# Edge-feature product moved into the second SAGE stage, and the attention's division moved behind the turn to edge rows

## What was changed

The edge product leaves `attention` and runs in `sage`, one group per step: a load, four transposes and a product on TensorE, two copies on ScalarE, a store. Its result goes to a tensor of its own, which the last gather reads. In `attention` the unnormalised exponentials are turned to edge rows as soon as they exist (`over`), between the last two scans' TensorE work. Behind the last scan the denominators, set to zero where the exponential is zero, are turned by a sum over relations (`heads`), and the division is made on the turned rows of 128x112 elements (`divide`).

```diff
+class EdgeProduct:
+
...
+    def load(self, sp):
+        def stage(g, h, b):
+            need(sp, self.turned, g - 1)
+            if not (isinstance(g, int) and g == self.full):
+                sp.dma_start(self.rows[b][:, :, :].rearrange("p j a -> p (j a)"),
+                             self.edge_attr[bass.ds(g * W, W), :].rearrange("(p j) a -> p (j a)", j=G)
+                             ).then_inc(self.row_in[b], 16)
...
+    def store(self, sp):
+        def stage(g, h, b):
+            sp.wait_ge(self.taken, g + 1)
+            sp.dma_start(self.k.edge_part[bass.ds(g * W, W), :].rearrange("(p j) d -> p (j d)", j=G),
+                         self.out[b][:, :]).then_inc(self.stored[b], 16)
+        return stage
...
+    def turn(self, pe):
+        def stage(g, h, b):
...
+                pe.wait_ge(self.row_in[b], (h + 1) * 16)
+                rows = self.rows[b]
+            need(pe, self.copied, g)
+            for j in range(G):
+                last = self.nc.tensor.transpose(self.turn_bank[0:self.A, j * T:(j + 1) * T], rows[:, j, :],
+                                                self.k.ident[:, :])
+            last.then_inc(self.turned, 1)
+        return stage
+
+    def copy(self, act):
+        def stage(g, h, b):
+            need(act, self.multiplied, g - 1)
+            act.wait_ge(self.turned, g + 1)
+            self.nc.scalar.activation(self.turned_rows[b][:, :], self.turn_bank[0:self.A, :],
+                                      ACT.Copy).then_inc(self.copied, 1)
+        return stage
+
+    def product(self, pe):
+        def stage(g, h, b):
+            pe.wait_ge(self.copied, g + 1)
+            need(pe, self.taken, g)
+            multiply_rows(self.nc, self.bank, self.turned_rows[b], self.k.we[:, :], self.multiplied)
+        return stage
+
+    def take(self, act):
+        def stage(g, h, b):
+            if not (isinstance(h, int) and h <= 0):
+                act.wait_ge(self.stored[b], h * 16)
+            act.wait_ge(self.multiplied, g + 1)
+            self.nc.scalar.activation(self.out[b][:, :], self.bank[:, :], ACT.Copy).then_inc(self.taken, 1)
+        return stage
+
+
+def sage(kit, k, edge_attr, E):
...
-        B = [ctx.enter_context(nc.psum_tensor(f"{name}_bank{i}", [T, 512], F32)) for i in range(4)]
+        B = [ctx.enter_context(nc.psum_tensor(f"{name}_bank{i}", [T, 512], F32)) for i in range(6)]
+        edges = EdgeProduct(kit, k, ctx, edge_attr, E, B[4], B[5])
         src_g = Gather(kit, ctx, f"{name}_src", k.srcp_i, k.tab[0], XS)
...
-                steps(sp, k.NG, LAG, lambda at: rounds(at, [(0, load), (3, load_x), (LAG, store)]))
+                steps(sp, k.NG, LAG, lambda at: rounds(at, [(0, load), (0, edges.load(sp)), (3, load_x), (4, edges.store(sp)), (LAG, store)]))
+                edges.finish(sp)
...
                     multiply_rows(nc, B[2], AG[b], k.wl2[:, :], a_mul)
 
-                steps(pe, k.NG, LAG, lambda at: rounds(at, [(2, turn_s), (1, turn_d), (3, mul_a), (2, mul_b)]))
+                steps(pe, k.NG, LAG, lambda at: rounds(at, [
+                    (2, turn_s), (1, turn_d), (2, edges.product(pe)), (3, mul_a), (1, edges.turn(pe)), (2, mul_b)]))
...
 
                 steps(act, k.NG, LAG, lambda at: rounds(at, [
-                    (5, lambda g, h, b: ln.root(act, k.eps[:, 0:1], g, b)), (2, copy_base), (1, copy_own), (3, relu),
+                    (5, lambda g, h, b: ln.root(act, k.eps[:, 0:1], g, b)), (2, edges.take(act)), (1, edges.copy(act)),
+                    (2, copy_base), (1, copy_own), (3, relu),
...
-class EdgeProduct:
...
-def attention(kit, k, M, edge_attr, E):
+def attention(kit, k, M):
...
-        edges = EdgeProduct(kit, k, ctx, edge_attr, E, psum[2:4], psum[4:6])
-        AHEAD, BESIDE, LAST = (9, 4, 6), (7, 6), 2
...
         with nc.Block() as block:
-            @block.sync
-            def _(sp):
-                edges.store(sp)
-
...
-                nc.gpsimd.memset(edges.last_rows[:, :, :], 0.0).then_inc(edges.clear, 1)
+                nc.gpsimd.tensor_tensor(heads[:, :, :], k.head_sel[:, 0, :, :], k.head_sel[:, 1, :, :], ALU.add).then_inc(in_heads, 1)
+                for r in range(2, R):
+                    pool.wait_ge(in_heads, r - 1)
+                    nc.gpsimd.tensor_tensor(heads[:, :, :], heads[:, :, :], k.head_sel[:, r, :, :], ALU.add).then_inc(in_heads, 1)
...
-                edges.on_act(act, sum(AHEAD))
                 act.wait_ge(act_in, 1)
...
-                edges.on_act(act, sum(BESIDE))
                 for n in range(M // 4):
-                    edges.on_act(act, LAST)
-                    act.wait_ge(out_mul, n + 1)
+                    act.wait_ge(over_mul, n + 1)
                     p = psum[n % 2][:, 0:4 * CHUNKS * H].rearrange("p (j c h) -> p j c h", j=4, h=H)
                     for j in range(4):
                         ins = nc.scalar.activation(beta[:, 4 * n + j, :, :], p[:, j, :, :], ACT.Copy)
-                    ins.then_inc(out_took, 1)
-                edges.on_act(act, edges.groups + 1 - edges.act_n)
+                    ins.then_inc(over_took, 1)
 
...
                 sc.scan(dve, link, work, score[:, :], k.same84[:, :], k.prod_f[:, :], k.flow_f, ALU.add, True)
                 sc.scan(dve, link, peak, work[:, :], k.next84[:, :], k.prod_b[:, :], k.flow_b, ALU.max, False)
                 v.sem_inc(flowed, 1)
+                by_four = k.beta[:, :, :].rearrange("p (c j) h -> p j c h", c=CHUNKS)
+
+                def divide(n):
+                    low, rows = under[n % 2], by_four[:, 4 * n:4 * n + 4, :, :]
+                    sums = psum[2 + n % 2][:, 0:4 * CHUNKS * H].rearrange("p (j c h) -> p j c h", j=4, h=H)
+                    dve.wait_ge(under_mul, n + 1)
+                    v.tensor_scalar(low[:, :, :, :], sums, TINY, None, ALU.max).then_inc(under_took, 1)
+                    dve.wait_ge(under_took, n + 1)
+                    link(v.reciprocal(low[:, :, :, :], low[:, :, :, :]))
+                    dve.wait_ge(over_took, n + 1)
+                    link(v.tensor_tensor(rows, rows, low[:, :, :, :], ALU.mult))
+
                 for n in range(M // 4):
                     at = slice(n * W, (n + 1) * W)
                     dve.wait_ge(with_own, n + 1)
-                    link(v.reciprocal(peak[:, at], peak[:, at]))
-                    v.tensor_tensor(score[:, at], score[:, at], peak[:, at], ALU.mult).then_inc(factors, 1)
+                    v.scalar_tensor_tensor(peak[:, at], score[:, at], 0.0, peak[:, at], ALU.is_gt, ALU.mult
+                                           ).then_inc(unders, 1)
+                    if n >= 2:
+                        divide(n - 2)
+                divide(M // 4 - 2)
+                divide(M // 4 - 1)
 
             @block.tensor
             def _(pe):
-                edges.on_pe(pe, AHEAD[0])
                 pe.wait_ge(spread_out, 1)
                 for n in range(M // 4):
                     need(pe, took, n - 1)
...
                         ins = nc.tensor.transpose(psum[n % 2][0:Q, j * T:(j + 1) * T],
                                                   by_tile[:, 4 * n + j, :, :].rearrange("p c n -> p (c n)"), k.ident[:, :])
                     ins.then_inc(turned, 1)
-                for guests in AHEAD[1:] + BESIDE:
-                    edges.on_pe(pe, guests)
-                    sc.pe_scan(pe)
+                def over(some):
+                    for n in some:
+                        need(pe, over_took, n - 1)
+                        for j in range(4):
+                            t = 4 * n + j
+                            ins = nc.tensor.matmul(psum[n % 2][:, j * CHUNKS * H:(j + 1) * CHUNKS * H],
+                                                   score[:, t * T:(t + 1) * T], k.head_w[:, :], start=True, stop=True)
+                        ins.then_inc(over_mul, 1)
+
+                sc.pe_scan(pe)
+                sc.pe_scan(pe)
+                pe.wait_ge(act_out, 2)
+                over(range(OVER))
+                sc.pe_scan(pe)
+                over(range(OVER, M // 4))
+                sc.pe_scan(pe)
+                pe.wait_ge(in_heads, R - 1)
                 for n in range(M // 4):
-                    edges.on_pe(pe, LAST)
-                    pe.wait_ge(factors, n + 1)
-                    need(pe, out_took, n - 1)
+                    pe.wait_ge(unders, n + 1)
+                    need(pe, under_took, n - 1)
                     for j in range(4):
                         t = 4 * n + j
-                        ins = nc.tensor.matmul(psum[n % 2][:, j * CHUNKS * H:(j + 1) * CHUNKS * H],
-                                               score[:, t * T:(t + 1) * T], k.head_w[:, :], start=True, stop=True)
-                    ins.then_inc(out_mul, 1)
-                edges.on_pe(pe, edges.groups + 1 - edges.pe_n)
+                        ins = nc.tensor.matmul(psum[2 + n % 2][:, j * CHUNKS * H:(j + 1) * CHUNKS * H],
+                                               peak[:, t * T:(t + 1) * T],
```

(73 more changed lines are left out.)

## What the kernel has to compute

```python
# layer 1, second SAGE convolution
agg = agg / jnp.maximum(deg, 1.0)[:, None]
return agg @ Wl + bl + h @ Wr
...
# layer 2, for each of 3 relations and 4 heads
smax = jax.ops.segment_max(score, dst, num_segments=N)
ex = jnp.exp(score - smax[dst])
denom = jax.ops.segment_sum(ex, dst, num_segments=N)
alpha = ex / denom[dst]
...
# layer 4
e = (edge_feat @ We1 + be1) @ We2 + be2
msg = jax.nn.relu(e + node_feat[src])
```

## Where the time went without the edit

| what | before |
|---|---|
| median of 3 runs | 2690.64 us (2688.48 to 2691.88) |
| profiled execution, its own time | 2693.2 us |
| its span in the profile | 2691.5 us |
| mean granted TensorE clock, share of full speed | 0.918 |
| busy: TensorE, VectorE, ScalarE, GpSimd | 81%, 76%, 68%, 61% |

### Profiler output for the unedited kernel

The page is one execution under the profiler, slowest core; times in us unless marked ns, Lnnn a source line. Parts: engine busy times, 40 slices in busy tenths (PEclk is TensorE's granted clock), DMA queues, the critical chain, the costliest instruction groups (busy, mean ns, idle before and its releaser), DMA issues. The chain is left out here.

```text
span 2691.5 us, 61156 instructions
## 1 busy us (share of the span) xinstructions
PE 2170.9 (81%) x12396; PEld 1640.2 (61%) x12396; DVE 2034.2 (76%) x5246; ACT 1837.2 (68%) x6996; POOL 1639.9 (61%) x1703
## 2 busy tenths in 40 slices
PE   1599999999997666669998898979998888778882
PEld 0266666666665566545555577868887555556551
DVE  6789999999999688869996646858998334367672
ACT  0389999999999466655553434648988666667772
POOL 1177776676764777667770012348785777737776
PEclk9599999999999799979996558989999999989997
DMA  1067888888887577745552218987776788744441
GB/s 37 8 215 256 260 262 267 262 262 267 261 271 249 164 204 195 187 129 149 146 148 82 79 70 258 329 236 222 235 235 211 225 242 246 231 142 120 121 127 41
DMA packets 644426, 514.94 MB, mean 191 GB/s; under 512 B 87643, under 2 KB 528338, under 8 KB 644324
## 3 DMA queue, kind: packets, MB, share of 16 engines
q1 hardware_dynamic: 599986, 426.23, 50.9%
q0 software_dynamic: 43904, 87.26, 12.7%
q10 hardware_dynamic: 462, 0.60, 0.1%
HBM read 259.32 MB, written 256.90 MB: 192 GB/s over the span
## 5 line engine op out<-in xcount | busy, mean ns | idle before, releaser
L965 POOL DMA_INDIRECT dn_XD<-x,dn_ends x196 | 195.6, 998 | 157.1 <-DMA x_own<-dn_XD 107.6
L2214 POOL DMA_INDIRECT out<-gi_OUT,gi_now x196 | 232.6, 1187 | 95.9 <-issue 50.3
L965 POOL DMA_INDIRECT dn_XS<-x,dn_ends x196 | 204.8, 1045 | 99.4 <-DMA dn_ends<-ends_i 52.6
L840 POOL DMA_INDIRECT lg_XS<-tab,lg_src_now x196 | 203.7, 1039 | 85.2 <-issue 57.9
L1044 PE MATMUL dn_bank<-pair_mix,dn_YT 128*128 128x256 f32 x784 | 195.2, 392 | 55.4 <-DVE dn_YT L1149 55.4
L822 POOL DMA_INDIRECT gc_XS<-tab,gc_src_now x196 | 200.8, 1024 | 53.8 <-issue 45.7
L879 ACT ACTIVATE dn_sp_square<-dn_Y 128x128 f32<-128x128 f32 x784 | 230.4, 303 | 2.0 <-DVE dn_Y L1180 2.0
L822 POOL DMA_INDIRECT s_XS<-tab,s_src_now x196 | 191.2, 976 | 56.0 <-issue 44.0
L822 POOL DMA_INDIRECT ga_XS<-tab,ga_src_now x196 | 186.2, 950 | 61.9 <-issue 56.4
L1044 PEld LDWEIGHTS dn_bank<-pair_mix,dn_YT 128*128 128x128 f32 x784 | 140.9, 189 | 92.2 <-DVE dn_YT L1149 76.4
L1605 PE MATMUL ga_bank<-w_cat,ga_DFT 128*128 128x396 f32 x392 | 156.1, 522 | 5.0 <-DVE ga_Z L1684 4.5
(11 more groups left out here) (405 smaller groups left out, 7682.2 us busy)
## 6 DMA issues: line engine op xcount, KB each, us to landing
dn_X<-x SPq DMA_DIRECT2D x98, 256.0 KB
tab<-dn_X1R SPq DMA_DIRECT2D x98, 256.0 KB
tab<-dn_H1R SPq DMA_DIRECT2D x98, 256.0 KB
tab<-dn_X2R SPq DMA_DIRECT2D x98, 256.0 KB
tab<-dn_X3R SPq DMA_DIRECT2D x98, 256.0 KB
x_own<-dn_XD SPq DMA_DIRECT2D x98, 128.0 KB, 3.2
tab<-dn_HR SPq DMA_DIRECT2D x98, 128.0 KB, 3.5
s_XD<-tab SPq DMA_DIRECT2D x49, 256.0 KB
```

Source lines behind the costliest of these rows:

```text
L840: pool.indirect_dma_start(self.bufs[b][:, j * T:(j + 1) * T], None, self.table, bass.IndirectOffsetOnAxis(ap=self.now[b][:, j:j + 1], axis ...
L965: pool.indirect_dma_start(buf[b][:, j * T:(j + 1) * T], None, x, bass.IndirectOffsetOnAxis(ap=ends[b][:, j, which:which + 1], axis=0)).the ...
L2214: pool.indirect_dma_start(out, bass.IndirectOffsetOnAxis(ap=now[b][:, j:j + 1], axis=0), OUT[b][:, j * T:(j + 1) * T], None, bounds_check= ...
```

## Timing with the edit

| | before | changed |
|---|---|---|
| median of 4 runs each | 2689.56 us (2687.62 to 2691.88) | 2662.91 us (2661.47 to 2671.60) |
| profiled execution, span | 2691.5 us | 2660.4 us |
| mean granted TensorE clock | 0.918 | 0.926 |

The account below looks back on a forecast made before the run. The prediction took VectorE's scan chain, held up by TensorE, to bound attention and gathers to pace the SAGE stage. From 2691 us, minus 83 in attention plus 20 in SAGE, it gave 2628 us, range 2608 to 2650.

Parts of the forecast that it names:

- The gain in attention: In attention, 34 us of VectorE waits and 49 us behind the last scan were to go, 83 us.
- the price in the second SAGE stage: In the SAGE stage, each group's added TensorE and ScalarE work was charged at 0.4 us, 20 us in all.
- Attention's waits: In attention, VectorE's idling before the turned scores (15.6 us) and four row copies (22.1 us) shrinks, saving 34 us.
- The tail behind the last scan: At attention's end, about 71 us falls to 22 us, 13.4 us of it seven head sums, saving 49 us.
- The SAGE stage's slack: In the SAGE stage, gathers pace 5.2 us groups; added work nearly fills TensorE's 1.8 and ScalarE's 1.5 us of slack.
- a case of 93 us: TensorE at half clock for most of the SAGE stage: 1.9 us more a group, 2701 us; chance slower 0.03.

## Review

### Why the prediction was wrong

The kernel became faster, as forecast, but by 27 us to 2663 us, not by 62 us to 2628 us. The gain in attention was sized nearly right; the price in the second SAGE stage was forecast at 20 us and measured 53 us. Both are set out here, with the step that failed.

- Attention's waits: the forecast was that VectorE's waits behind the guest edge products, ahead of the score copies and of four row copies, would give back 34 us. Measured, 34 us: the wait ahead of the score copies went from 14.5 to 1.23 us, and each scan's row copy waits 0.39 us.
- The tail behind the last scan: the forecast was from 71 to 22 us, with seven products on TensorE as its body. It is 25.9 us, and the body is VectorE's chain, not TensorE's: from 1572.4 to 1592.4 us VectorE works without a gap. So that the size came out near is in part luck. It is a little long because VectorE's first four masked denominators took 1.6 to 1.8 us each, against 0.69 us for the later ones, while GpSimd still added to the next blocks. In all attention gave 79 us for 83 forecast. With the edge work left out of the SAGE stage and only zeros stored, the kernel took 2616 us, 75 us below the kernel before.
- The SAGE stage's slack: the forecast was that gathers go on pacing the stage, that the added work nearly fills the slack behind them, and that a group (512 edges, one pass of the stage's loop) costs 0.4 us more. That overlap did not hold: TensorE no longer waits for gathers; they wait for TensorE, 40.8 us in 200 us. The pace is now a ring: TensorE turns the own rows, makes edge product, neighbour product, edge turn and base product; ScalarE copies the base and then the own rows; only then may TensorE turn the next own rows. At full clock a pass of it takes 5.61 us, 0.37 us above the old mean of 5.24 us. That this is nearly the 0.4 us forecast is luck: the forecast had no ring, and its 0.4 us was worked out from no row.
- The step that failed most is the clock: the prediction priced each group at full clock and kept the low clock for a chance of 3%, as a case of 93 us. In fact the clock fell from 1.0 to 0.5 (2.4 to 1.2 GHz) within 17 of 44 groups, as it does in 13 in the kernel before. Before, a gather came last and hid the falls; on the ring each costs 1.6 us (7.25 for 5.61 us). The 1.9 us a group that the prediction gave to a stage mostly at half clock was too small as well: a group with half clock in only part of it took 2.0 us above the old mean.

Over the 44 groups read in both profiles, 48 us were lost: about 16 by the ring at full clock, 27 by falls, and 5 by groups in which ScalarE's wait for a store of edge rows held up the ring. Taken to all 49 groups, this is the 53 us of the stage.

The main cause of the missing gain is therefore that the edge work turned a stage paced by gathers into one paced by a ring through TensorE and ScalarE, on which every fall of the clock counts in full. Three runs show it. With ScalarE's copy of the own rows put ahead of its edge and base copies, and all work kept, the changed kernel took 2627 us for 2663, and the stage 296 us for 332, 17 us above the kernel before; the median group at full clock came down from 5.64 to 5.26 us, and 4 groups had a fall. The same reordering in the kernel before gave 2687 us for 2689, no change, though 6 more groups had a fall: there neither the ring nor the clock was on the path. With the store of the edge product issued a step earlier, a full-clock group was the same 5.61 us, and in an execution with 31 fallen groups the stage took 351 us.

ScalarE's two added copies and its wait for the stores did not make the ring: without the copies (and with the edge term left out of the result) a full-clock group still took 5.56 us, and with the store issued earlier, and that wait gone, 5.61 us. The wait costs a little beside it: it lengthened 8 of 27 full-clock groups of the changed kernel, 5 us in all. The clock's part was moved by itself too: six turns of the identity that nothing reads, put where TensorE waits for ScalarE, cut the fallen groups from 17 to 3 and the kernel to 2653 us. The gain stayed at 10 us because the wait for the stores then lengthened 25 groups, and the median full-clock group by 0.28 us. What exactly makes the clock fall in a given group stays open; the mean clock differs from one execution to the next.

The Trainium skill, in "TensorE: Matmul & The Clock Gate", section "HAM oscillation — how this bites in real kernels", describes a loop in which a wait for a DMA in every pass lets the clock drop, so that the next pass starts at half rate. The trace agrees that falls recur within a loop that waits in every pass, 17 in 44 groups; but here the wait is for ScalarE's copy, 0.8 us in most groups, and most passes have no fall. That work put into the wait made falls rare, 3 for 17, this case's own run shows.

### What to carry to other kernels

Before work is moved into the slack of a stage, walk its ring once: which engine's in-order queue would hold the buffer that the next step needs, and how long is that path with the new work in it. If the ring comes within a few tenths of a microsecond of the old pace, order the queue so that the release comes first (here ScalarE's copy of the own rows ahead of its other copies, 36 us) before counting the slack as free. And price a stage that TensorE comes to pace at the mix of clocks that its rows show, not at full clock: falls that cost next to nothing behind a gather cost 1.6 us each here.

### What was not expected of the hardware

- The clock falls in a stage where TensorE is busy 85% of the time (205 of 240 us, mean clock 0.89), and useless turns that raised this to 92% gave 0.98. The busy share alone does not order the clocks: the kernel before had 0.93 at 65%, and the changed kernel with its store a step earlier 0.82 at 88%. In that execution TensorE stood idle for at most 0.89 us at a time from 900 to 1140 us, and the clock fell in 31 of 44 groups all the same.
- VectorE's 84x512 masked multiply, with both inputs in SBUF, took 1.63 to 1.76 us while GpSimd's adds of the same shape ran, and 0.69 us once they were done. The Trainium skill, in "SBUF — State Buffer", section "Who interferes with whom", says that a VectorE instruction with two SBUF inputs contends with a GpSimd instruction that reads SBUF; the trace agrees, and the seven adds took 9.99 us for 9.04 before.
